# Attention blocks that overlap, and weight chunks shared out anew, in a fused attention and ternary feed-forward layer

## The edit

- Attention steps: the first two extra score matmuls of a step go behind the first and the second half of the step's own scores, a third one (now in steps 2, 5, 8, 11) behind the value matmuls. The value matmuls of a block's last step go behind the first scores of the next block, and the transposed maxima (turn_max) ahead of the value matmuls of step 14.
- Chunks: two in steps 1, 4, 7, 10 and 13 and one in the others, 21 per block, with a pause of two steps where a scale is computed. 162 chunks lie in attention, among them the whole absolute-value pass of the down matrix and its scale; the last 30 go into the first two feed-forward tiles.
- Every third chunk of a second pass is finished by GpSimd (a clamp behind the scaling) and VectorE (a subtraction that writes fp8), not by ScalarE. ScalarE finishes its chunks in their own step and not one step later.
- Loads of chunks are issued once a slot was freed in an earlier step; chunks 160 to 175 use nine slots, not five.
- The first block of tokens is loaded in four pieces, each with a semaphore of its own.

```diff
+        _k = len(QUANT) - 1
+        ON_ACT[_i] = _k % 3 != 2
+        if ON_ACT[_i]:
+            _cq += 1
+            FREE[_i] = ("wq", _cq)
+        else:
+            _cw += 1
+            FREE[_i] = ("wqv", _cw)
+        QUANT.append((_cq, _cw))
...
+    if ND1 <= _i < NSTM:
+        _s = (0, 9, 1, 10, 2, 11, 3, 12, 4)[_i % 9]
...
-        k = 2 if _j in (5, 9, 13) else 1
-        if (_b, _j) >= GSUM_AT and (_b, _j) <= GSC_AT:
+        k = 2 if _j in (1, 4, 7, 10, 13) else 1
+        for _e in (NGU1, ND1):
+            if _n < _e:
+                k = min(k, _e - _n)
+        if _wait:
             k = 0
-        if _n < NGU1 and _n + k > NGU1:
-            k = NGU1 - _n
+            _wait -= 1
+            if _wait == 0:
+                SC_AT.append((_b, _j))
         ATT_CH[(_b, _j)] = list(range(_n, _n + k))
         _n += k
-assert ATT_CH[GSC_AT[0], GSC_AT[1] + 1][0] == NGU1
+        if k and _n in (NGU1, ND1):
...
-for _t in range(3):
+for _t in range(2):
     for _o in range(NOB):
         _z = _t * NOB + _o + 1
-        k = _left * _z // 24 - _left * (_z - 1) // 24
+        k = _left * _z // 16 - _left * (_z - 1) // 16
...
-MX_AT = [2, 2, 2, 2, 3, 2, 2, 3, 2, 2, 3, 2, 2, 3, 0, 0]
+
+MX_AT = [2, 2, 3, 2, 2, 3, 2, 2, 3, 2, 2, 3, 2, 2, 0, 0]
...
-        ahead = NST - 1
         n_ld = 0
         for b in range(NQB):
             for j in range(16):
-                last = ATT_CH[(b, j)][-1] if ATT_CH[(b, j)] else n_ld - ahead - 1
-                while n_ld < min(last + ahead + 1, N_ATT):
+
+                here = ATT_CH[(b, j)][0] if ATT_CH[(b, j)] else 0
+                while n_ld < N_ATT and (PREV[n_ld] is None or PREV[n_ld] < here):
                     w_load(n_ld)
                     n_ld += 1
                 if b == NQB - 1 and j == 2:
                     x_load(0)
                 if b == NQB - 1 and j == 13:
                     turn_x(0)
+        while n_ld < N_ATT or PREV[n_ld] < N_ATT:
+            w_load(n_ld)
+            n_ld += 1
...
-        for sb in range(NXT):
+        for a in range(4):
+            gp.dma_start(out=xts[:, 0, 2 * a:2 * a + 2, :], in_=xT[0, :, 2 * a:2 * a + 2, :]
+                         ).then_inc(sm["lx%d" % a], 16)
+        for sb in range(1, NXT):
...
+            n_y[0] += 1
+            if not ON_ACT[i]:
+
+                gp.wait_ge(sm["wy"], n_y[0])
+                gp.tensor_scalar(wst[SLOT[i]][:], wst[SLOT[i]][:], MAGIC + 1.0,
+                                 MAGIC - 1.0, ALU.min, ALU.max).then_inc(sm["wz"], 1)
...
+            if ON_ACT[i]:
+                return
+            if CH[i][0] == 2:
+                if i >= NSTM and i - 3 < NSTM:
+
+                    v.wait_ge(sm["wq"], QUANT[NSTM - 96][0])
+                v.wait_ge(sm["wz"], FREE[i][1])
+                v.tensor_scalar(chunk_dst(i), wst[SLOT[i]][:], MAGIC, None, ALU.subtract,
+                                saturate=False).then_inc(sm["wqv"], 1)
...
+                n_sl = MX_AT[j] if b < NQB - 1 else 0
+                for _ in range(min(n_sl, 2)):
+                    score_max(m // 4, m % 4)
+                    m += 1
+                if (b, j) in SC_AT:
+                    k = SC_AT.index((b, j))
+                    w_scale(2 * k, 2 + k)
                 if j == 3 and b >= 1:
                     row_inv(b - 1)
-                if b < NQB - 1:
-                    for _ in range(MX_AT[j]):
-                        score_max(m // 4, m % 4)
-                        m += 1
-                    if m == 32 and MX_AT[j]:
-                        block_max()
+                if n_sl == 3:
+                    score_max(m // 4, m % 4)
+                    m += 1
+                if m == 32 and n_sl:
+                    block_max()
                 for i in ATT_CH[(b, j)]:
                     chunk(i)
-                if (b, j) == GSUM_AT:
-                    w_sum(0, NGU1)
-                if (b, j) == GSC_AT:
-                    w_scale(0, 2)
+                if (b, j) in SUM_AT:
+                    k = SUM_AT.index((b, j))
+                    w_sum((0, NGU2)[k], (NGU1, ND1)[k])
...
-                if DSC_AT == (t, ob):
-                    w_sum(NGU2, ND1)
-                    w_scale(2, 3)
...
+                elif ON_ACT[i]:
+                    chunk_sign(i)
...
+            if sb >= 1:
+                pe.wait_ge(sm["ldx%d" % (sb % NXT)],
+                           16 * (sb // NXT + (1 if sb % NXT else 0)))
...
+                if sb == 0 and hc % 2 == 0:
+                    pe.wait_ge(sm["lx%d" % (hc // 2)], 16)
...
-                i.then_inc(sm["ss"], 1)
+                    if c == 1:
+                        i.then_inc(sm["ss"], 1)
+                    if c < n_sl:
+                        score_slot(m // 4, 4 * (b + 1) + m % 4)
+                        m += 1
+                if (b, j) in SC_AT:
+                    k = SC_AT.index((b, j))
+                    sum_weights(1 + k, 2 * k, 2 + k)
                 if j == 3 and b >= 1:
                     turn_sums(b - 1)
-                if b < NQB - 1:
-                    for _ in range(MX_AT[j]):
-                        score_slot(m // 4, 4 * (b + 1) + m % 4)
-                        m += 1
-                if (b, j) == GSC_AT:
-                    sum_weights(1, 0, 2)
                 if b == NQB - 1 and j == 5:
                     o_proj(0)
-                if j >= 1:
-                    attend(g - 1)
                 if j == 15 and b < NQB - 1:
                     turn_max(b + 1)
                     row_at[b + 1] = n_mx[0]
-            attend(16 * b + 15)
+                if g >= 1:
+                    attend(g - 1)
+                if n_sl == 3:
+                    score_slot(m // 4, 4 * (b + 1) + m % 4)
+                    m += 1
+        attend(127)
...
-                    pe.wait_ge(sm["wq"], 16 * (ob // 2 + 1))
+                    pe.wait_ge(sm["wq"], QUANT[16 * (ob // 2 + 1)][0])
+                    pe.wait_ge(sm["wqv"], QUANT[16 * (ob // 2 + 1)][1])
```

More of the change, by code:

```diff
@@ L33 @@
 NSTL = 5
+NSTM = 176
 NXT = 4
@@ L55 @@
 ON_ACT = {}
+QUANT = [(0, 0)]
 FREE = {}
-_cv = _ca = _cq = 0
+_cv = _ca = _cq = _cw = 0
 for _i, (_p, _w, _r, _c) in enumerate(CH):
@@ L68 @@
     else:
-        _cq += 1
-        FREE[_i] = ("wq", _cq)
+        _k = len(QUANT) - 1
[7 more added lines that the diff above has]
+        QUANT.append((_cq, _cw))
 NGU1 = 64
@@ L84 @@
     _last[_s] = _i
-GSUM_AT = (3, 6)
-GSC_AT = (3, 8)
 ATT_CH = {}
-_n = 0
+SUM_AT, SC_AT = [], []
+_n, _wait = 0, 0
 for _b in range(NQB):
     for _j in range(16):
-        k = 2 if _j in (5, 9, 13) else 1
-        if (_b, _j) >= GSUM_AT and (_b, _j) <= GSC_AT:
+        k = 2 if _j in (1, 4, 7, 10, 13) else 1
[3 more added lines that the diff above has]
+        if _wait:
             k = 0
-        if _n < NGU1 and _n + k > NGU1:
-            k = NGU1 - _n
+            _wait -= 1
+            if _wait == 0:
+                SC_AT.append((_b, _j))
         ATT_CH[(_b, _j)] = list(range(_n, _n + k))
         _n += k
-assert ATT_CH[GSC_AT[0], GSC_AT[1] + 1][0] == NGU1
+        if k and _n in (NGU1, ND1):
+            SUM_AT.append((_b, _j))
+            _wait = 2
+assert len(SC_AT) == 2
 N_ATT = _n
@@ L104 @@
 _left = NCH - _n
-for _t in range(3):
+for _t in range(2):
     for _o in range(NOB):
         _z = _t * NOB + _o + 1
-        k = _left * _z // 24 - _left * (_z - 1) // 24
+        k = _left * _z // 16 - _left * (_z - 1) // 16
         if _n < ND1 and _n + k > ND1:
             k = ND1 - _n
-        if _z == 24:
+        if _z == 16:
             k = NCH - _n
@@ L126 @@
         "mx", "mxr", "mcol", "mrow", "ss", "pexp", "av", "hev", "wob",
-        "wav", "waa", "wacc", "wsc", "wy", "wq", "vst",
+        "wav", "waa", "wacc", "wsc", "wy", "wz", "wq", "wqv", "vst",
         "ve", "pw", "xf", "gd", "sil", "ud", "hm", "hf", "yd", "z2", "ov"]
@@ L130 @@
 SEMS += ["ldx%d" % i for i in range(NXT)]
+SEMS += ["lx%d" % i for i in range(4)]
 SEMS += ["xl%d" % i for i in range(NX)]
@@ L246, in x_load @@
             elif t < NX:
-                sy.wait_ge(sm["wq"], 96)
+                sy.wait_ge(sm["wq"], QUANT[96][0])
+                sy.wait_ge(sm["wqv"], QUANT[96][1])
             else:
@@ L300, in sp_program @@
                 for i in FFN_CH.get((t, ob), []):
-                    while n_ld < min(i + NSTL, NCH):
+                    while n_ld < NCH and PREV[n_ld] < i:
                         w_load(n_ld)
                         n_ld += 1
+                while t == 1 and ob == 7 and n_ld < NCH:
+                    w_load(n_ld)
+                    n_ld += 1
                 if ob == 2 and t >= 1:
@@ L349, in w_shift @@
                              ALU.mult, ALU.add).then_inc(sm["wy"], 1)
+            n_y[0] += 1
[3 more added lines that the diff above has]
+                                 MAGIC - 1.0, ALU.min, ALU.max).then_inc(sm["wz"], 1)
+        n_y = [0]
         for sb in range(NXT, NQB):
@@ L358, in pool_program @@
                 for i in ATT_CH[(b, j)]:
```

(33 more changed lines are left out.)

## The program it belongs to

```python
x = layernorm(x + attention(x))     # x: 8 x 4096 x 1024, one head of 128
x = layernorm(x + ffn(x))

# attention
q, k, v = x @ w_q, x @ w_k, x @ w_v            # each 4096 x 128
A = softmax(q @ k.T / sqrt(128))
y = ((A @ v) * head_dim_mask) @ w_o

# ffn, INNER = 4096
def weight_quant(w):
    scale = 1 / clip(mean(abs(w)), 1e-5)
    return clip(round(w * scale), -1, 1) / scale
def act_quant(x):
    scale = 127 / clip(max(abs(x), axis=-1), 1e-5)
    return clip(round(x * scale), -128, 127) / scale
bitlinear = lambda x, w: act_quant(x) @ weight_quant(w).T
y = bitlinear(silu(bitlinear(x, w_gate)) * bitlinear(x, w_up), w_down)
```

## The kernel as it stood

| | us |
|---|---|
| time, median of 3 runs | 1837.63 (1837.62 to 1837.93) |
| the profiled execution's own time | 1852.52 |
| its span on the slowest core (6) | 1851.0 |
| its span on core 0, read below | 1833.2 |
| PE busy, core 6 | 1750.1 (95%) |
| VectorE (DVE) busy, core 6 | 1065.2 (58%) |
| ScalarE (ACT) busy, core 6 | 484.0 (26%) |
| GpSimd (POOL) busy, core 6 | 155.1 (8%) |

### Profiler output for the unedited kernel

One profiled execution on the slowest core, in us unless ns is written; L12 is line 12 of the kernel. 1 busy time (PEld: TensorE's weight loads), 2 busy tenths in 40 slices (PEclk: granted clock), 3 DMA queues, 4 the chain that ended last, 5 costly groups with the idle time before them and its releaser, 6 DMA issues.

```text
span 1851.0 us, 23495 instructions; the slowest of 8 cores (1826.7 to 1851.0 us)
## 1 busy us (share of the span) xinstructions
PE 1750.1 (95%) x7844; PEld 888.7 (48%) x7844; DVE 1065.2 (58%) x1884; ACT 484.0 (26%) x626; POOL 155.1 (8%) x177
## 2 busy tenths in 40 slices
PE   5899999999777999999999999999999999999997
PEld 4666666665333444444444444444444444444443
DVE  1376754454663666666555666666655556666652
ACT  1255558886352111111111111111111111111110
POOL 1000035420152000000000000000000000000000
PEclk9988889999888999999999999999999999999999
DMA  9776757776685222222222322222222322222212
GB/s 302 254 203 194 207 160 228 225 222 197 193 227 139 53 52 53 62 58 52 52 52 66 71 52 52 63 52 58 52 52 52 69 69 52 52 63 52 46 35 57
DMA packets 204452, 196.55 MB, mean 106 GB/s; under 512 B 170288, under 2 KB 170288, under 8 KB 203184
## 3 DMA queue, kind: packets, MB, share of 16 engines
q1 hardware_dynamic: 202896, 176.71, 36.0%
q0 software_dynamic: 1440, 18.35, 3.1%
HBM read 136.32 MB, written 16.78 MB: 83 GB/s over the span
## 4 chain that ended last, share of the span: by engine, by line
PE 84%; DVE 7%; DMA 3%; issue 3%; ACT 1%; SPq 1%; POOL 0%; DVEq 0%; POOLq 0%; ACTq 0%
PE ps_y L838 24%; PE ps_a L860 20%; PE ps_a L853 20%; PE ps_m L703 4%; PE ps_a L807 3%; PE ps_y L787 3%; PE ps_a L809 3%; PE ps_y L791 3%; DMA wst<-wdT 1%; DVE mpar L412 1%; DVE h L529 1%; PE ps_a L753 1%; DMA xts<-xT 1%; PE ps_a L762 1%; PE ps_a L769 1%
## 5 line engine op out<-in xcount | busy, mean ns | idle before, releaser
L853 PE MATMUL ps_a<-wg,xq 128*128 128x512 fp8e4 x2048 | 488.8, 382 | 11.3 <-DMA xq<-xf 11.3
L860 PE MATMUL ps_a<-wu,xq 128*128 128x512 fp8e4 x2048 | 483.8, 379 | 1.0 <-DVE h L529 0.3
L838 PE MATMUL ps_y<-wd,hqT 128*128 128x512 fp8e4 x2048 | 449.1, 380 | 17.2 <-ACT wd L628 13.8
L682 ACT ACTIVATE sg<-ps_a,sgu 128x512 f32<-128x512 f32 x256 | 175.8, 687 | 1100.9 <-PE ps_a L853 1095.2
L529 DVE TENSOR_TENSOR h<-sg,ps_a 128x512 f32<-128x512 f32 x256 | 175.3, 685 | 446.9 <-PE ps_a L860 419.9
L838 PEld LDWEIGHTS ps_y<-wd,hqT 128*128 128x128 f16 x2048 | 200.6, 98 | 261.0 <-issue 21.1
L853 PEld LDWEIGHTS ps_a<-wg,xq 128*128 128x128 f16 x2048 | 198.7, 98 | 257.0 <-issue 26.0
L860 PEld LDWEIGHTS ps_a<-wu,xq 128*128 128x128 f16 x2048 | 199.5, 98 | 245.6 <-issue 11.2
L412 DVE TENSOR_REDUCE mpar<-ps_m 128x1 f32<-128x512 f32 x256 | 166.3, 687 | 155.7 <-PE ps_m L703 152.6
L532 DVE TENSOR_REDUCE hmx<-h 128x1 f32<-128x512 f32 x256 | 175.7, 686 | 27.1 <-DVE h L529 0.9
L670 ACT ACTIVATE pt<-ps_a 128x1024 fp32r<-128x1024 f32 x128 | 130.9, 1024 | 110.7 <-PE ps_a L809 110.1
(11 more groups left out here) (79 smaller groups left out, 960.7 us busy)
## 6 DMA issues: line engine op xcount, KB each, us to landing
wst<-wgT SPq DMA_DIRECT2D x64, 512.0 KB, 5.1
wst<-wuT SPq DMA_DIRECT2D x64, 512.0 KB, 4.9
wst<-wdT SPq DMA_DIRECT2D x64, 512.0 KB, 6.0
xts<-xT POOLq DMA_DIRECT2D x8, 2048.0 KB, 18.5
xb<-x SPq DMA_DIRECT2D x32, 512.0 KB, 3.7
out<-xb SPq DMA_DIRECT2D x32, 512.0 KB, 2.6
wqkv<-w_qkv POOLq DMA_DIRECT2D x1, 1536.0 KB, 10.6
wof<-w_o SPq DMA_DIRECT2D x1, 512.0 KB, 3.9
```

The source lines that it names most:

```text
L682: s.activation(sg[:, k % 2, :], ps_a[:, k % 2, :], ACTF.Silu, bias=0.0, scale=sgu[:, t % 4, 0:1]).then_inc(sm["sil"], 1)
L838: i = pe.matmul(ps_y[:, hf_, :], hqT[:, t % 2, oc, :], wd8[:, oc, hf_ * 512:(hf_ + 1) * 512], start=(oc == 0), stop=(oc == NOC - 1))
L853: i = pe.matmul(ps_a[:, k % 2, :], xq[:, t % 2, ic, :], wg8[:, ic, ob * 512:(ob + 1) * 512], start=(ic == 0), stop=(ic == NHC - 1))
L860: i = pe.matmul(ps_a[:, 2 + k % 2, :], xq[:, t % 2, ic, :], wu8[:, ic, ob * 512:(ob + 1) * 512], start=(ic == 0), stop=(ic == NHC - 1))
```

## Forecast, written ahead of the run

PE was taken to set the kernel's end, with gains where it still waits. Terms: 20 (extra score matmuls) - 5 (overlap) + 5 (start) + 28 (feed-forward entry) = 48 us less, so 1790 us, range 1776 to 1814.

## Measured

Run time went down by 1.6%.

The ratio of the changed kernel's time to that of the kernel before is 0.9842, with a 95% interval of 0.9818 to 0.9865: 1808.7 us against 1837.6, or 29 us less. (Two of the four executions after, 1846.14 and 1909.26 us, show one die at a lower granted clock than the other; the ratio leaves them out.) The profiled execution took 1808.82 us; its slowest core has a span of 1807.3 us, core 0 one of 1798.8.

The account below looks back on a forecast made before the run.

Parts of the forecast that it names:

- The extra score matmuls: Attention: moving the third behind the value matmuls and spreading the others removes 28 waits for maxima, about 20 us gained.
- The overlap of the blocks: Attention: gains little; evacuating a block's output now precedes the next block's first exponential, charged as a 5 us cost.
- Attention as a whole: Attention: 20 us from removed waits for maxima less 5 us charged for the block overlap, 15 us.
- The start: First load, in four pieces: first matmul about 10 us earlier, but the next load is waited for; 5 us gained.
- The entry to the feed-forward tiles: Feed-forward entry: 36 us are lost to waits, low granted clock and the 20 us ahead; 28 us expected back.
- its three causes: Feed-forward entry: some thirteen more chunks finished in attention, down scale there, first activation transpose not queued; 28 us together.
- The rival of the forecast: Attention: late loads or GpSimd hold up VectorE and ScalarE, blocks take 48 us, gain gone, 1840 us; held unlikely.

## Looking back

### Why the prediction held its direction and missed its size

The changed kernel took 1808.7 us against 1837.6, 29 us less; the forecast was 48 us less, 1790 us. Two things made the gain. Spreading the extra score matmuls over a step, the third of them behind the value matmuls, is worth 21 us: with all of them put back in one row the kernel is 21 us slower and the 28 waits of 0.7 us for a maximum return. And fewer weight chunks are left for the first feed-forward tiles. The stage behind attention took 1400.9 us before and 1384.8 after; without any chunks in it it took 1367.1 and 1364.0 us. So the chunks cost 34 us there before and 21 us after, and this part is worth 13 us; the other 3 us gained in that stage are not explained. The rest of the change gives back about 8 us in attention. The largest loss is inside the part that gains: a third of the second pass was handed from ScalarE to GpSimd and VectorE, and with all of it on ScalarE the kernel is 18 us faster than the changed one, at 0.9745 of the time before.

- **The extra score matmuls (forecast 20 us): right.** Measured 21 us, by the run that puts them back in a row. What the third alone is worth was not separated from the other two.
- **The overlap of the blocks (forecast a cost of 5 us): right in the wait, open in the time.** The wait for exponentials rose from 2.6 to 7.2 us. With the value matmuls back at the block's end it falls to 0.5 us, and the ratio to the kernel before is 0.9833 in place of 0.9842, within the uncertainty of both. The mean attention is then 4.4 us shorter, but the slowest core gains nothing (328.5 us against 328.8): the granted clock in attention is 0.94 to 0.97 on six cores and 0.99 on two, while it is 0.97 to 1.00 in the changed kernel.
- **A cost that was not counted:** the matmuls that turn the row sums (turn_sums, step 3) stood ahead of their step's two extra score matmuls and now stand behind them. These hold both PSUM buffers, and VectorE takes a chunk's absolute values (L469) before the maximum (L441) that frees one. So PE waits 4.4 us in six pieces; in the block shown it issued the two at 138.36 and 139.06 us and went on at 140.72:

```profile
138.36 0.40 PE L736 MATMUL ps_m<-kt,qt 128*128 128x512 f32 x1
...
138.77 1.21 DVE L469 TENSOR_REDUCE wpar<-wst 128x1 f32<-128x1024 f32 x1
...
139.90 0.68 DVE L441 TENSOR_REDUCE mpar<-ps_m 128x1 f32<-128x512 f32 x1
...
140.72 1.02 PE L753 MATMUL ps_m<-onesf,rsrow 1*128 1x1 f32 x8 [1.25 <-DVE mpar L441]
```

- **Attention as a whole (forecast 15 us): 13.3 us** (340.1 to 326.8 us). Its two costs, 4.6 us more wait for exponentials and 4.4 us for turn_sums, come to 9 us, near the 8 that are missing from 21. The forecast had one of them; that its sum is near is in part luck.
- **The start (forecast 5 us): wrong, it brought nothing.** The first matmul starts 6.4 us earlier on core 0 (12.9 us against 19.3) and the first attention score 2.0 us earlier; the mean of the latter is 90.8 us before (cores 0 to 5) and after. The step that failed was to take an earlier first matmul for an earlier block. PE then waits for the other pieces, and the last one is used at 18.1 to 19.7 us on the eight cores, where the whole load was there at 18.0 to 19.5. The DMA engines ran at a share of 1.0 from 10 to 80 us in both kernels (core 0). The second block starts at 25.1 to 26.8 us on the eight cores in place of 25.1 to 27.6, on four of them behind a wait for its own load. From there on no block waits for its load, and PE takes 8.1 us for each in both (cores 0 and 1). Starts of the first projection's matmuls, core 0, before and after:

```profile
19.31 3.75 PE L753 MATMUL ps_a<-xts,wqkv 128*128 128x512 f32 x8 [19.31 <-DMA xts<-xT]
...
27.64 1.98 PE L753 MATMUL ps_a<-xts,wqkv 128*128 128x512 f32 x8
...
12.93 1.19 PE L790 MATMUL ps_a<-xts,wqkv 128*128 128x512 f32 x2 [12.93 <-DMA xts<-xT]
...
18.38 1.19 PE L790 MATMUL ps_a<-xts,wqkv 128*128 128x512 f32 x2 [0.52 <-DMA xts<-xT]
...
25.40 2.08 PE L790 MATMUL ps_a<-xts,wqkv 128*128 128x512 f32 x8 [0.54 <-DMA xts<-xT]
```

- **The entry to the feed-forward tiles (forecast 28 us): 16.1 us, the main miss.** Two of its three causes came true: there are fewer chunks, and the down scale is computed in attention. On core 0 the wait for the last down chunk (9.7 us) and that for the down matrix's sum (4.5) went, and the one ahead of turning the last block's row sums, in the first feed-forward tile, fell from 8.1 to 2.4 us. The third, that the first activation transpose would no longer queue behind chunks, was a misreading: in the kernel before it left at 426.51 us, its data ready at 426.4. It is the later transposes that queue, by 4.9 and 6.1 us before and by 4.4 and 1.7 us after, and PE waits as long for them as it did (8.1 and 8.4 us). And no price was put on finishing a third of the chunks by GpSimd and VectorE. With all of them on ScalarE the stage takes 1372.8 us, 28 less than before. That this is the figure that was forecast is no proof of its terms, as it belongs to another kernel.

The waits of PE behind attention in the kernel before that changed (core 0, 425 to 580 us), and below them what is left of the second after the change; then the transposes of the kernel before:

```profile
PE ps_a L853 <- DMA xq<-xf: 8.1, 1, 8.1
PE ps_m L720 <- DVE xb L477: 8.1, 1, 8.1
PE ps_m L727 <- DVE wacc L440: 4.5, 1, 4.5
...
PE ps_m L753 <- DVE xb L514: 2.4, 1, 2.4
```

```profile
426.51 1.35 SPq L267 DMA_TRANSPOSE xq<-xf  x1
...
507.43 0.43 DVE L506 TENSOR_SCALAR xf<-xf 128x1024 f16<-128x1024 f16 x1
...
514.00 1.50 SPq L267 DMA_TRANSPOSE xq<-xf  x1
```

How the split of the second pass costs is read from the changed kernel's chain of waits on core 0 (start, length in us, what):

```profile
449.09 0.68 DVE wd L464
449.77 0.61 DVE h L566
450.38 0.14 issue
450.51 1.90 PE ps_a L904 x8
...
452.46 0.69 DVE wd L464
...
453.21 0.33 SPq L272
...
453.63 4.24 DMA xq<-xf
```

The activations of the next tile were ready at 449.2 us (L543, started at 448.02, took 1.16). Their transpose stands in SyncE's queue behind the load of a chunk, and that load waits until VectorE has finished an earlier chunk (L464) and freed its slot, at 453.15: the transpose left 4.4 us late. With all chunks on ScalarE it left at 446.24 in the same tile, within 1 us of its data, and the next one at 478.80 in place of 492.06. VectorE itself stood in order for chunks of GpSimd, and during the longest of these waits, 4.8 us, GpSimd was itself waiting for the chunk's load. VectorE's waits for them in the changed kernel between 405 and 580 us, core 0:

```profile
DVE wd L464 <- POOL wst L377: 12.6, 4, 4.8
```

PE pays twice for some of its own waits, as the granted clock is lower behind them. The mean is 0.87 over the 70 us from 435 us on, against 1.00 with the chunks on ScalarE. Behind the wait of 5.7 us for transposed activations eight matmuls took 3.57 us, where eight take 1.73 in undisturbed stretches: 1.2 GHz in place of 2.4:

```profile
444.73 1.73 PE ps_a L897 x8
...
458.11 3.57 PE ps_a L897 x8
```

A second cost, to which the split adds, shows in the same tiles. Minimum, median and maximum duration (ns) of an instruction of VectorE that runs once per tile, and of GpSimd's scaling, in the changed kernel:

```profile
L535 DVE TENSOR_SCALAR sgu<-wmean,am x32: 228/229/847, 406.9 to 1699.7; 128x2 f32<-128x2 f32 x32
...
L371 POOL TENSOR_SCALAR wst<-wst,wscal x96: 1112/1126/2992, 223.9 to 496.9; 128x1024 f32<-128x1024 f32 x96
```

The 128x2 operation took 847 ns where 229 is its median, and GpSimd's scaling took up to 2992 ns. A case of each, in the changed kernel: the small operation ends with the GpSimd instruction that had started before it (447.26 and 447.23 us), and the long scaling started beside a long VectorE instruction and ended 1.0 us after it (465.44 and 464.46 us):

```profile
446.16 1.07 POOL L377 TENSOR_SCALAR wst<-wst 128x1024 f32<-128x1024 f32 x1 [0.16 <-POOL wst L371]
446.44 0.82 DVE L535 TENSOR_SCALAR sgu<-wmean,am 128x2 f32<-128x2 f32 x1
...
461.25 3.21 DVE L590 TENSOR_SCALAR hf<-h,hs 128x4096 f16<-128x4096 f32 x1
462.45 2.99 POOL L371 TENSOR_SCALAR wst<-wst,wscal 128x1024 f32<-128x1024 f32 x1
```

The Trainium skill, "SBUF — State Buffer", section "Who interferes with whom", says that VectorE and GpSimd share one pair of ports, that tensor_scalar can be among VectorE's instructions that take it, and that the one that comes second is blocked for the whole instruction; by that rule the trace agrees, in both directions. With the chunks on ScalarE this does not go away, as GpSimd still scales them: the 128x2 operation is then never over 230 ns, but VectorE's conversion of the activations (L543) takes up to 1075 ns where 427 is its median (1157 in the changed kernel), and the scaling up to 2078. How much of the 12 us that the split costs in this stage is this and how much the order of the queues was not separated.

The rival of the forecast, that loads or GpSimd come late and the gain is gone, did not come true in attention: 249 GB/s were moved there (core 0, 92 to 405 us), and the waits of the extra score matmuls for maxima fell to 0.4 us. It came true in part at the entry, where GpSimd and the loads it waited for were late (10.8 us of waits for loads of the down matrix, core 0).

### What to carry to other kernels

Handing work to an idle engine is paid in the queues of the engines that take part: the clamp on GpSimd and the subtraction on VectorE took 1.0 and 0.7 us each in the first feed-forward tiles (medians, core 0), but they stood in order before the products, and the slot that they freed late held up a transpose in a third queue. Ask of each moved instruction who stands behind it, and what stands behind the buffer that it frees. Where two PSUM buffers feed a slow reader, count every user in a row, not only the one that waits today.

### What the runs showed of the hardware that was not expected

Granted clock can be lower where PE waits less, and take back what a removed wait gives. In attention without the block overlap PE was busy for 306 to 308 of 313 us on all cores, and the granted clock was 0.94 to 0.97 on cores 0 to 5 and 0.99 on cores 6 and 7 of the same execution; attention took 319 to 329 us on the former and 315.5 and 318.3 on the latter. The kernel with the extra score matmuls back in their row, with PE busy for 282 to 283 us of that stretch, was granted 0.99 to 1.00 on every core.

This is not the drop behind a wait. In stretches of 10 us in which PE was busy throughout, the granted clock was 0.81, and cores went down in pairs at nearly the same times: 0 with 1, 2 with 3, 4 with 5. Nor does it take the removal of a wait. The changed kernel without its last 30 chunks has attention as it was, with PE busy for 300 to 302 us, and was granted 0.94 on cores 0 to 3 (attention 333 to 335 us) and 0.98 to 0.99 on cores 4 to 7 (325 to 329). A stretch of core 0 without the overlap, then one of core 0 without the last chunks:

```profile
240.00:250.00 10.00, 10.00 (x39) 7.44 (x39) 6.79 (x11) 6.54 (x7) 9.50 (x9) 0.81 0.89 277
...
240.00:250.00 10.00, 10.00 (x40) 7.30 (x39) 7.32 (x12) 7.07 (x8) 9.48 (x9) 0.81 0.91 269
```

Why some cores were granted less at the same load, and one execution more than another, stays open. A difference of a few us in attention between two of these kernels is therefore only as good as the clocks beside it.
